# A decoder layer on eight cores: the last batch's output projection in the cross part, both parts reordered

**Trace summary.** How to read it: one execution, slowest core, us unless ns; L and a number is a source line. 1 busy time by engine, 2 the same in 40 slices (tenths; PEclk the granted TensorE clock), 3 DMA queues, 4 the chain that set the end, 5 groups by cost and what they waited for, 6 DMA issues and landing times. The chain is left out here.

```text
span 395.8 us, 9960 instructions; the slowest of 8 cores (394.4 to 395.8 us)
## 1 busy us (share of the span) xinstructions
PE 362.0 (91%) x3040; PEld 317.2 (80%) x3040; DVE 346.8 (88%) x1440; ACT 264.4 (67%) x872; POOL 211.7 (53%) x345
## 2 busy tenths in 40 slices
PE   1958899999999999999999988959999999999897
...
DVE  4699999999999999999998973888999999898593
ACT  2663389855888679687798986765654866665141
POOL 0197367784586568668658862555173127207023
PEclk9978799999999999999999989988999999999999
...
DMA packets 9775, 13.87 MB, mean 35 GB/s; under 512 B 4252, under 2 KB 7164, under 8 KB 9596
## 3 DMA queue, kind: packets, MB, share of 16 engines
...
## 5 line engine op out<-in xcount | busy, mean ns | idle before, releaser
L458 POOL TENSOR_TENSOR s_sm<-s_sm,s_rinv 128x512 f32<-128x512 f32 x64 | 65.1, 1040 | 37.0 <-DVE s_rinv L935 36.9
L621 ACT ACTIVATE s_sm<-s_sm,s_nm 128x256 f32<-128x256 f32 x128 | 63.3, 504 | 7.2 <-DVE s_nm L926 7.2
L926 DVE CUSTOM_DVE_ANT_0 s_sm<-s_ps,s_mb 128x256 f32<-128x256 f32 x128 | 46.6, 419 | 0.7 <-issue 0.2
L1564 ACT ACTIVATE w_raw<-w_raw,nmx 128x120 f32<-128x120 f32 x112 | 42.5, 383 | 3.7 <-PEq L215 3.7
L1945 PE MATMUL x_ps<-x_x2th,wh 128*128 128x256 f32 (+1 forms) x136 | 40.2, 296 | 1.7 <-DVE x_x2tl L1672 1.5
L1945 PE MATMUL x_ps<-x_x2th,wl 128*128 128x256 f32 (+1 forms) x136 | 38.3, 281 | 0.0
L1945 PE MATMUL x_ps<-x_x2tl,wh 128*128 128x256 f32 (+1 forms) x136 | 38.3, 281 | 0.0
L635 ACT ACTIVATE s_pt<-s_ps 128x512 f32<-128x512 f32 x64 | 35.4, 600 | 4.1 <-PE s_ps L1146 2.8
L1506 POOL TENSOR_TENSOR x_hrl<-x_hf,x_hrh 128x256 fp32r<-128x256 f32 x32 | 22.9, 735 | 27.5 <-ACT x_hrh L1620 27.4
L1146 PE MATMUL s_ps<-idn,s_sm 128*128 128x128 f32 x256 | 34.6, 276 | 0.3 <-DVE s_nm L926 0.3
L967 PE MATMUL s_ps<-s_pt,s_va 128*64 128x256 f32 x256 | 33.7, 403 | 0.0
...
## 6 DMA issues: line engine op xcount, KB each, us to landing
...
```

The source lines that it names most:

```text
L458: nc.gpsimd.tensor_tensor(two, two, rinv[:, u % DEEP, 2 * j:2 * j + 2].unsqueeze(2) .broadcast_to([P, 2, L]), ALU.mult).then_inc(pr_ready[ ...
L621: ins = nc.scalar.activation(sm[:, u % DEEP, h, :], sm[:, u % DEEP, h, :], ACT.Exp, bias=nm[:, u % DEEP, h:h + 1], scale=-1.0, accum_out=r ...
L926: ins = nc.vector.tensor_tensor_reduce(out=sm[:, u % DEEP, h, :], in0=fb.bank(s)[:, i * L:(i + 1) * L], in1=mb[:, t, :], scale=-SCALE, sca ...
L1564: ins = nc.scalar.activation(lm[:, t, h, :], lm[:, t, h, :], ACT.Exp, bias=nmx[:, t, h:h + 1], scale=-1.0, accum_out=sm[:, t, h:h + 1])
```

**Timings so far.**

- median of three runs: 401.38 us (398.07 to 401.49)
- profiled execution: its time, its span: 397.56 us, 395.8 us
- cores: 394.4 to 395.8 us, granted TensorE clock 0.970 to 0.983
- busy: TensorE matmul, VectorE, ScalarE, GpSimd: 362.0, 346.8, 264.4, 211.7 us
- DMA: 13.87 MB, 35 GB/s over the span

**Task.**

```python
x = x + attn(layernorm(x))        # 256 tokens, 16 heads of 64, 4 key heads, 64 keys chosen per query
    # att = softmax of the scores of the chosen keys; out = att @ v * sigmoid(x @ Wog + bog); return out @ Wo
x = x + xattn(layernorm(x), ctx)  # 16 heads of 16, 120 context rows, mask, times group_prob; ends in @ wo_k
x = x + moe(layernorm(x))         # 8 experts of 128, the best 2 of them through 2 of 4 groups
```

**Modification.** The stages `b_w0.3`, `b_w1a.3` and `b_w1b.3` leave the self part. Two stages `z_w.3.0` and `z_w.3.1` in the cross part do the same product, one for each half of the rows, in banks of the experts' set. `ot` moves into the storage that both parts share, and the experts' hidden activations `hr` use the same bytes. New waits: the normalisation and the bias add of batch 3 wait until both are drained, and the split of the down weights (which are written over `Wo`) and the first write of `hr` wait until the products are made. Both orders are new throughout. In the cross list `z_w.3.0` comes after five of batch 0's eight transposes of probability tiles (`c_p`), and `z_w.3.1` after the projection of batch 0's cross output (`c_w.0`).

```diff
@@ SELF_ORDER, its end @@
-    b_t.3.7.1 y_ct.3 b_g.3.6 x_e.3.1.0 b_h.3.6 b_h.3.7 b_o.3.6 b_o.3.7 b_g.3.7 y_q.3.0 y_q.3.1 x_e.3.1.1 b_w1a.3
-    b_w0.3 b_w1b.3
+    b_t.3.6.1 b_g.3.6 b_g.3.7 b_t.3.7.0 b_t.3.7.1 b_o.3.6 b_o.3.7 x_e.3.1.0 y_ct.3 b_h.3.6 b_h.3.7 y_q.3.0 y_q.3.1
+    x_e.3.1.1
@@ self_attention @@
-        ot = {k: sb("ot" + k, [P, HT, L], R) for k in "hl"}
+        ot = both.ot
@@ CROSS_ORDER, its head @@
-    c_re.0.0 c_ns.2.0 c_p.0.0.0 c_xb.0 c_p.0.0.1 c_e.0.2.0 c_e.0.2.1 c_v.0 c_r.0.0 c_e.0.3.0 c_p.0.1.0 c_kb.1.0
-    c_p.0.1.1 c_p.0.2.0 c_kv.1 c_e.0.3.1 c_ct.1 c_p.0.2.1 c_re.0.1 c_rb.0.0 c_r.0.1 c_p.0.3.0 c_p.0.3.1 c_kd.1.0
-    c_rb.0.1 c_ol.0.0 c_o.0.0 c_kb.1.1 c_ns.2.1 c_ol.0.1 w_down.0.0 c_ng.1 c_oh.0.0 c_o.0.1 c_l.1.0.0 c_oh.0.1
...
+    c_p.0.0.0 c_p.0.0.1 c_p.0.1.0 c_e.0.2.0 c_ns.2.0 c_ct.1 c_ns.2.1 c_v.0 c_xb.0 c_kv.1 c_re.0.0 c_ns.2.2 c_r.0.0
+    c_p.0.1.1 c_p.0.2.0 c_r.0.1 c_kd.1.0 z_w.3.0 c_e.0.2.1 c_e.0.3.0 c_e.0.3.1 c_rb.0.0 c_p.0.2.1 c_p.0.3.0 c_rb.0.1
+    c_p.0.3.1 c_ol.0.0 c_ol.0.1 c_ng.1 c_ns.2.3 c_kb.1.0 c_ns.2.4 c_re.0.1 c_s.1.0.0 c_s.1.0.1 c_s.1.1.0 c_kb.1.1
+    c_o.0.0 c_o.0.1 c_l.1.0.0 c_oh.0.0 c_oh.0.1 c_v.1 c_l.1.0.1 c_kd.1.1 c_w.0 c_n2.0.0 c_n2.0.1 c_n2.0.2 c_n2.0.3
+    c_n2.0.4 c_ct.2 c_p.1.0.0 c_n2.0.5 c_n2.0.6 c_s.1.1.1 c_e.1.0.0 c_e.1.0.1 c_e.1.1.0 c_e.1.1.1 c_n2.0.7 c_n2.0.8
+    c_n2.0.9 w_down.0.0 w_down.0.1 z_w.3.1 c_n2.0.10 c_p.1.0.1 c_n2.0.11 c_n2.0.12 c_n2.0.13 c_x2.0 c_kv.2 c_p.1.1.0
...
@@ -1290,7 +1289,7 @@
         gs2 = sb("gs2", [P, 2, L])
         hu = w2_raw[:, n_lm:n_lm + E * L].rearrange("p (e n) -> p e n", e=E)
         hf = sb("hf", [P, 4, L])
-        hr = {k: sb("hr" + k, [P, E, L], R) for k in "hl"}
+        hr, ot = both.hr, both.ot
         ob = sb("ob", [P, T, C])
 
         psb = [ctx.enter_context(nc.psum_tensor(f"x_ps{i}", [P, 512], F)) for i in range(8)]
@@ -1320,7 +1319,7 @@
             return [("l", s[1], s[2] * (HPT // HC) + half, s[3]) for half in range(HPT // HC)]
 
         ff = Fills(psb[0:4], full[0:4], free[0:4],
-                   [s for s in stages if s[0] in ("f_gt", "f_g2", "f_gu", "f_cb", "f_dn")])
+                   [s for s in stages if s[0] in ("z_w", "f_gt", "f_g2", "f_gu", "f_cb", "f_dn")])
         fc = Fills(psb[4:8], full[4:8], free[4:8],
                    [n for s in stages if s[0] in ("c_kv", "c_xt", "c_q", "c_l", "c_p", "c_rb", "c_o", "c_w", "c_x3")
                     for n in (logits(s) if s[0] == "c_l" else [s])])
@@ -1495,6 +1494,10 @@
                     if k:
 
                         fc.wait_drained(pool, ("c_w", k - 1))
+                    if k == batches - 1:
+
+                        for t in range(T):
+                            ff.wait_drained(pool, ("z_w", k, t))
                     nc.gpsimd.tensor_tensor(xb[:, :, :], x1[:, k, :, :],
                                             cst[:, K_XOB:K_XOB + C].unsqueeze(1).broadcast_to([P, T, C]),
                                             ALU.add).then_inc(xb_ready, 1)
@@ -1521,6 +1524,10 @@
                     n, = a
                     here = slice(n * DN_CH, (n + 1) * DN_CH)
                     act.wait_ge(down_in, 16)
+                    if n == 0:
+
+                        for t in range(T):
+                            ff.wait_full(act, ("z_w", batches - 1, t))
                     nc.scalar.activation(dn["h"][:, here], dn_raw[:, here], ACT.Copy).then_inc(down_hi, 1)
                 elif kind == "c_ct" and k > 1:
 
@@ -1614,9 +1621,9 @@
                     else:
 
                         act.wait_ge(hf_ready, (k * E + e) // 2 + 1)
-                    if k and e == 0:
-
-                        ff.wait_full(act, ("f_dn", k - 1, T - 1))
+                    if e == 0:
+
+                        ff.wait_full(act, ("f_dn", k - 1, T - 1) if k else ("z_w", batches - 1, T - 1))
                     nc.scalar.activation(hr["h"][:, e, :], hf[:, e % 4, :], ACT.Copy).then_inc(hr_hi, 1)
                 elif kind == "f_gu":
 
@@ -1730,6 +1737,10 @@
                 kind, k, a = s[0], s[1], s[2:]
                 if kind == "c_ns":
                     n, = a
+                    if k == batches - 1 and n == 0:
+
+                        for t in range(T):
+                            ff.wait_drained(dve, ("z_w", k, t))
                     if k > 2 or n:
 
                         dve.wait_ge(guess, (k - 2) * NG + n)
@@ -1745,6 +1756,12 @@
 
                         fc.wait_full(dve, ("c_xt", k - 1))
                     normalise(xn, x1[:, k], mv, rstd).then_inc(xn1_ready, 1)
+                elif kind == "z_w":
+
+                    t, = a
+                    ff.wait_full(dve, s)
+                    ff.drained(nc.vector.scalar_tensor_tensor(x1[:, k, t, :], ff.bank(s)[:, 0:C], 0.25, x1[:, k, t, :],
+                                                              ALU.mult, ALU.add), s)
                 elif kind == "c_xt":
 
                     halves_lo(fc, s, xnt, L, xnt_hi, k - 1)
@@ -1968,6 +1985,12 @@
                                 lambda m, c: ctt[m][:, c, :], CT)
                     fc.filled(project(fc.bank(s)[0:LC, CT * LC:CT * LC + C], lambda m, c: ctt[m][:, c, :],
                                       weight(O_XV, C, 0, C), CT), s)
+                elif kind == "z_w":
+
+                    t, = a
+                    ff.wait_free(pe, s)
+                    ff.filled(project(ff.bank(s)[:, 0:C], lambda m, c: ot[m][:, c, t * P:(t + 1) * P],
+                                      weight(O_WO, C, 0, C), HT), s)
                 elif kind == "c_xt":
 
 
@@ -2152,6 +2175,8 @@
         self.kf_ready, self.kr_ready = sem("kf_ready"), sem("kr_ready")
         self.q_hi, self.qx_ready = sem("q_hi"), sem("qx_ready")
 
+        self.ot = {m: sb("ot" + m, [P, HT, L], R) for m in "hl"}
+        self.hr = {m: self.ot[m].rearrange("p e l -> p (e l)").rearrange("p (e l) -> p e l", e=E) for m in "hl"}
         self.kbd_all = sb("kbd", [P, 2, CT, HC, LC], R)
         self.kbd = {"h": self.kbd_all[:, 0, :, :, :], "l": self.kbd_all[:, 1, :, :, :]}
         self.lm = self.w2_raw[:, 0:T * HX * LC].rearrange("p (t h n) -> p t h n", t=T, h=HX)
```

More of the change, by code:

```diff
@@ L146 @@
 SELF_ORDER = ordered("""
[L147 to L201, removed]
@@ L202 @@
-    x_s.3.0.1.1 b_t.3.5.1 x_l.3.1.0 x_s.3.1.0.0 x_s.3.1.0.1 b_h.3.3 b_o.3.4 b_o.3.5 x_e.3.0.1 y_xn.3 b_n.3.7 b_g.3.4
-    b_g.3.5 x_l.3.1.1 x_s.3.1.1.0 x_s.3.1.1.1 w_next.3.4 b_h.3.4 b_h.3.5 b_t.3.6.0 b_t.3.6.1 b_t.3.7.0 y_xt.3
-    b_t.3.7.1 y_ct.3 b_g.3.6 x_e.3.1.0 b_h.3.6 b_h.3.7 b_o.3.6 b_o.3.7 b_g.3.7 y_q.3.0 y_q.3.1 x_e.3.1.1 b_w1a.3
-    b_w0.3 b_w1b.3
+    a_ns.0.0 a_ns.0.1 a_ns.0.2 a_ns.0.3 a_ns.0.4 a_norm.0 a_xn.0 w_split.0.0 a_xt.0 w_split.0.1 w_split.0.2 a_wt.0
+    w_split.0.3 w_split.0.4 w_split.0.5 a_iq.0 a_ik.0 a_vg.0.0 a_vg.0.1 a_s0.0.0 a_si.0.0 b_pj.0.0.0 a_s0.0.1 a_s0.0.2
@@ new lines @@
+    a_s0.0.3 a_th.0.0.0 w_split.0.6 b_pj.0.0.1 b_pj.0.1.0 a_m0.0.0 a_s1.0.0 a_r0.0.0 a_m0.0.1 a_th.0.0.1 a_th.0.1.0
+    a_ns.1.0 a_s1.0.1 w_split.0.7 a_ns.1.1 a_r0.0.1 a_s1.0.2 a_ns.1.2 a_th.0.1.1 a_s1.0.3 w_split.0.8 w_split.0.9
+    a_m1.0.0 a_m0.0.2 a_si.0.1 a_r0.0.2 a_r1.0.0 a_m0.0.3 b_kx.0.0 a_m1.0.1 a_r1.0.1 a_norm.1 a_r0.0.3 a_m1.0.2
+    a_m0.0.4 a_ns.1.3 a_r0.0.4 b_og.0.0 a_m0.0.5 b_qx.0.0 a_r1.0.2 a_r0.0.5 a_ns.1.4 a_m0.0.6 a_m1.0.3 b_pj.0.1.1
+    a_r1.0.3 b_og.0.1 a_r0.0.6 a_m1.0.4 b_s.0.0 a_m0.0.7 b_og.0.2 b_og.0.3 a_r1.0.4 a_m1.0.5 a_xn.1 a_r0.0.7 a_r1.0.5
@@ new lines @@
+    b_mk.0.0 a_m1.0.6 b_m.0.0.0 b_m.0.0.1 a_xt.1 b_qx.0.1 a_r1.0.6 b_pj.0.2.0 b_pj.0.2.1 b_kx.0.1 b_e.0.0 a_m1.0.7
+    a_vg.1.0 a_r1.0.7 b_n.0.0 b_mk.0.1 a_vg.1.1 b_m.0.1.0 b_m.0.1.1 b_m.0.2.0 b_m.0.2.1 a_iq.1 b_n.0.1 b_s.0.1 b_s.0.2
+    b_e.0.1 a_ik.1 b_qx.0.2 b_kx.0.2 b_pj.0.3.0 b_t.0.0.0 b_t.0.0.1 b_pj.0.3.1 a_si.1.0 b_s.0.3 b_e.0.2 b_m.0.3.0
+    b_m.0.3.1 a_wt.1 b_m.0.4.0 b_n.0.2 b_s.0.4 a_th.1.0.0 b_t.0.1.0 b_t.0.1.1 a_s0.1.0 b_g.0.0 a_s0.1.1 b_e.0.3
+    b_e.0.4 a_th.1.0.1 b_m.0.4.1 b_g.0.1 b_n.0.3 b_o.0.0 b_o.0.1 a_ns.2.0 b_pj.1.0.0 b_pj.1.0.1 a_s0.1.2 a_s0.1.3
@@ new lines @@
+    b_qx.0.3 b_t.0.2.0 b_kx.0.3 a_m0.1.0 b_n.0.4 b_t.0.2.1 a_r0.1.0 b_t.0.3.0 b_t.0.3.1 a_ns.2.1 b_m.0.5.0 b_h.0.0
+    b_h.0.1 a_th.1.1.0 b_m.0.5.1 a_m0.1.1 a_si.1.1 b_m.0.6.0 b_m.0.6.1 a_s1.1.0 b_s.0.5 b_s.0.6 b_e.0.5 b_o.0.2
+    a_r0.1.1 a_th.1.1.1 b_e.0.6 b_n.0.5 a_ns.2.2 b_o.0.3 a_norm.2 b_g.0.2 b_g.0.3 a_s1.1.1 b_m.0.7.0 b_m.0.7.1
+    a_m0.1.2 b_s.0.7 b_t.0.4.0 a_ns.2.3 a_ns.2.4 a_s1.1.2 b_t.0.4.1 a_r0.1.2 a_s1.1.3 b_qx.1.0 a_m0.1.3 b_pj.1.1.0
+    a_m1.1.0 b_t.0.5.0 b_h.0.2 b_h.0.3 b_pj.1.1.1 b_t.0.5.1 a_r1.1.0 a_r0.1.3 a_m1.1.1 a_m0.1.4 b_o.0.4 b_o.0.5
@@ new lines @@
+    b_e.0.7 b_g.0.4 a_r1.1.1 a_r0.1.4 a_m1.1.2 a_xn.2 b_g.0.5 a_ns.3.0 a_m0.1.5 a_r1.1.2 b_n.0.6 b_n.0.7 b_og.1.0
+    b_og.1.1 b_og.1.2 a_xt.2 b_pj.1.2.0 b_pj.1.2.1 b_kx.1.0 a_r0.1.5 a_m1.1.3 a_m0.1.6 b_kx.1.1 b_h.0.4 b_h.0.5
+    a_vg.2.0 a_r0.1.6 a_r1.1.3 a_m0.1.7 a_m1.1.4 a_ik.2 a_r1.1.4 a_r0.1.7 b_mk.1.0 b_t.0.6.0 b_t.0.6.1 a_iq.2
```

(22 more changed lines are left out.)

89 lines of the change are left out of this document (50 added, 39 removed).

**After the run.** Slower: a run takes 0.88% more time than it did.

The changed kernel takes 404.71 us (median of 20 runs) beside 400.35 us for the kernel before in the same comparison. The ratio is 1.0088, with a 95% interval of 1.0057 to 1.0119: slower by 0.9%. The medians contain disturbed executions that the ratio leaves out. The profiled execution took 405.3 us, with a span of 403.5 us on its slowest core.

The account below looks back on a forecast made before the run. TensorE was taken to bound the kernel. About 4 us of idle time and 2 of clock, 6 us, less costs including about 1.5 us at the seam, gave net 4.5 us: 401.4 to about 396.9 us, range 391.5 to 402.

Parts of the forecast that it names:

- A new order has nothing to win: Long run of the cross part, 276 to 362 us: TensorE busy 85.76 of 86.00 us at full clock, so no gain.
- The moved work, 48 matmuls of 281 ns, 13.5 us: Last batch's output projection, from the self part's end to the cross part's head: 13.5 us moved, paying only by filling holes.
- The holes at the head of the cross part would be filled, 4 us: TensorE idle 6.96 us together between 244.5 and 276 us; moved matmuls would win back about 4 us of it.
- The uncovered seam, 1.5 us: End of the self part and change of parts: without the moved matmuls as cover, TensorE waits about 1.5 us.
- Two microseconds of clock to be won in the head: Stretch up to 276 us, granted clock 0.81: up to 2.6 us back if TensorE stops pausing, 2 expected.
- The way in which the prediction could fail: Both cross holes stay, 13.5 us join the head, seam costs 3 us or more: about 405 us; slower by over 1%: 0.13.

**Why the prediction was wrong.**

The prediction was 396.9 us, range 391.5 to 402; the kernel took 404.7, slower by 0.9% where a gain of 1.1% was forecast. The main cause is the new cross order, which left TensorE idle in a long stretch that was full before and made it 3 to 5 us longer on every core. Put beside the old cross order with everything else alike (new self order, projection not moved) it costs 1.8%, from 0.995 to 1.0128 of the time before (medians 398.5 and 404.2 us, 1.4%). The second cause is TensorE's clock behind the uncovered change of parts: with 20 matmuls of no use put into that idle time the changed kernel (in both cases with two VectorE steps moved, so that no core is late at the start) went from 1.0085 to 0.9965 (medians 402.4 and 398.4 us, 1.0%).

The ratios of single steps do not add up, as the halves of the change act on each other. Both new orders without the move made the kernel 1.3% slower, the move with both old orders 1.4%, and with the move in place the new orders cost nothing over the old ones (1.0088 beside 1.0136, intervals overlapping): only among them did the moved matmuls fill the holes at the head of the cross part. What the new cross order costs with the move in place was not measured by itself. The profiled executions show where the time went, here beside the six cores of the changed kernel that were not late at the start (the moved 48 matmuls are 5.8 us of the first row and of the third; the head has 189 matmuls instead of 122, 19 of them taken over from the last row):

| stretch | kernel before (all cores) | changed kernel |
|---|---|---|
| TensorE's last matmul of the self part, at | 245.0 to 245.9 us | 236.2 to 236.9 us |
| its pause at the change of parts | 1.4 us | 3.6 us |
| head: first cross matmul to batch 0's third transposes | 20.3 us | 22.8 to 27.2 us |
| from there to batch 3's third transposes | 101.6 to 102.9 us | 105.2 to 106.7 us |

Point by point:

- **"A new order has nothing to win" in the long run of the cross part.** True as said: TensorE was busy 85.76 of 86.00 us there. The step that failed is that the sum then put nothing for this stretch. An order with nothing to win can still lose. Between batch 0's and batch 3's third transposes the new one left TensorE idle for 5.2 us (both new orders, no move) and 5.8 us (whole change), where the old cross order left 0.2. TensorE waits there for VectorE's and GpSimd's results, the longest time 1.9 us. Behind that hole the granted clock fell on seven of eight cores of the changed kernel, and the stretch of 310 matmuls around it took 39.4 us at 0.96 instead of 37.9 at 1.00. Which placement in the list opens the holes was not tried.
- **The moved work, 48 matmuls of 281 ns, 13.5 us.** Mis-sized. 281 ns is the duration of one matmul from start to end, and neighbours overlap: their starts are 0.12 us apart. The end of the self part lost 42 matmuls and 4.9 us, and taking out 48 with the old orders saved 5.8 us. The row read for the prediction had it: 109 matmuls in 14.50 us is 0.133 us each. So the change took away 5.8 us of cover, not 13.5, and could carry 5.8 us of work into holes. The Trainium skill (Trainium Kernel Development and Optimization, Performance Expectations) says that matmul busy time is a bad measure of the distance to the roofline, because matmuls are pipelined; the trace agrees that they are, 281 ns beside 0.12 us.
- **The holes at the head of the cross part would be filled, 4 us.** Right for the whole change: idle time there fell from 5.6 to 6.2 us before to 1.9 us. But it needs the new order around it: with the old orders, and the moved halves put behind batch 0's last probability transposes and output projection, 5.3 to 5.9 us stayed idle and the move alone cost 1.4%. With the new orders in both cases the ratio is 1.0128 without the move and 1.0088 with it; the intervals overlap, so it is not shown that the move pays there.
- **The uncovered seam, 1.5 us.** TensorE's pause at the change of parts grew from 1.4 to 3.6 us, 2.2 us more, near enough. ScalarE's last exponentials end last there. What the sum left out is what followed. Before, the granted clock was 1.00 for over 15 us behind the 1.4 us; behind 3.6 us it stayed there on one core in eight, and on the others 189 matmuls took 24.1 to 27.2 us at 0.94 to 0.83 instead of 22.8. As one core of eight is nearly always among the unlucky, this is some 4 us of the measured time (an estimate: 27.2 less 22.8). With a useless filler that cut the pause to 1.2 us the clock was 1.00 on all eight, the head 22.8 us, and the slowest core of the profile 396.7 us instead of 400.8. Taking back half of the move gave the same full clock, with a pause of 1.4 us, at a ratio of 1.0003. The Trainium skill (TensorE: Matmul & The Clock Gate, What's actually happening) says that the low clock is the resting state and activity releases it; the trace agrees in that a pause 2.4 us shorter leaves the clock at 2.4 GHz.
- **Two microseconds of clock to be won in the head.** Not as forecast. The old low clock behind the holes of the head (0.89 to 0.97 over the head's 20.3 us) went away with the holes, but the head had taken 20.3 us on every core whatever its clock, so little was to be had there. In its place came the low clock behind the pause, which did cost time.
- **The self order.** The prediction gave it no term. Alone it makes the kernel 0.5% faster (ratio 0.995, interval 0.991 to 0.999): with it the cross part began at 243.5 to 244.9 us on seven of eight cores, 246.3 to 247.3 before. Why is open. The clock behind the start was 1.00 where it had been 0.92 to 0.95, over some 39 us, but the kernel passed that stretch no faster (39.4 to 39.6 us, 38.1 to 39.3 before), and the two orders place different work in it.
- **Late cores.** In the profiled execution of the changed kernel two cores came out of the start 5 us late, because a 128x2 VectorE step waited through three GpSimd weight splits instead of one. It is hardly the cause of the outcome: with that step placed elsewhere all cores kept step and the ratio was 1.0085 (1.0061 to 1.011). The old order has it too (no core in the profile before, two of eight in that of the move alone), so it blurs the comparisons more than it decides them.

The way in which the prediction could fail was named, holes that stay and a seam of 3 us, 405 us. The time came out so, in part by luck: the seam was as named (2.2 us, and the clock behind it, which was not named), but the head's holes were filled and other holes opened behind it.
